# One matrix in place of two projections in the last attention of an eight-core kernel

### What is the reference?

```python
xn = layernorm(x)                                  # x: (8, 4096, 1024)
# s: attention over xn
qkv = xn @ W_qkv + b_qkv                           # W_qkv: (1024, 3072)
q, k, v = split(qkv, 3)
scores = einsum('bid,bjd->bij', q, k) / sqrt(1024 * 256)
scores = scores * band_mask                        # row i sees j in i-255 .. i
s = layernorm(einsum('bij,bjd->bid', scores, v)) * ln_w + ln_b   # (this layernorm has weight and bias)
g = silu(ffn(xn))      # two layers: local softmax attention of 8 heads, gated feed-forward
out = x + s * g
```

### What was edited?

W_qkv is packed so that Wq and Wk lie with the model's output dimension on the partitions. At the start of the stretch TensorE builds M = Wk Wq^T (16 groups) and the products of the weights with the biases (128 matmuls of two columns and one more). A block then has 17 steps: 8 groups for k' = x M plus a bias, one group for a one-row key term, 8 for v. The scores are k' times the raw x of the tile and the ones behind it, plus a one-row matmul of the key term with ones. Four buffers hold x blocks. The scores of the four tiles of a block stand in steps 12, 16, 20 and 24 counted from the block's start, the product with v one step later each; the last two lie in the next block's steps 3 and 7.

```diff
-    _tiles = [j for j in range(_tc * 4 - 2, _tc * 4 + 2) if j >= 0] + ([30, 31] if _tc == 7 else [])
-        S_AT[_tc * 24 + 17 + _i if _i < 4 else 176 + 4 * _i + 4] = _j
-        PV_AT[(_tc + 1) * 24 + 4 * _i] = _j
-NG = 9 * 24 + 12
+NGB = 17
+for _j in range(32):
+    S_AT[NGB * (_j // 4) + 12 + 4 * (_j % 4)] = _j
+    PV_AT[NGB * (_j // 4) + 13 + 4 * (_j % 4)] = _j
+NG = NGB * NTC + 20
 ...
+        for q in range(16):
+            pe_m3(pe, q)
+        pe_b3(pe)
         for G in range(NG):
-            tc, g = divmod(G, 24)
+            tc, g = divmod(G, NGB)
 ...
+    def pe_m3(pe, q):
+        kc, h = divmod(q, 2)
+        if q >= 6:
+            pe.wait_ge(v_m, q - 5)
+        for d in range(NKC):
+            mm = pe.matmul(out=PS[:, q % 6, :], lhsT=W3[:, 1, d, kc * 128:(kc + 1) * 128],
+                           rhs=W3[:, 0, d, h * 512:(h + 1) * 512],
+                           start=(d == 0), stop=(d == NKC - 1))
+        mm.then_inc(pe_m, 1)
+
+    def pe_b3(pe):
+        pe.wait_ge(v_b, 2)
+        for r in range(2):
+            for m in range(NKC):
+                for d in range(NKC):
+                    pe.matmul(out=PS[:, 6, 16 * r + 2 * m:16 * r + 2 * m + 2],
+                              lhsT=W3[:, r, d, m * 128:(m + 1) * 128], rhs=bqk[:, d, :],
+                              start=(d == 0), stop=(d == NKC - 1))
+        pe.matmul(out=PS[0:1, 6, 32:34], lhsT=bpb[:, 0:1], rhs=ones_m[:, 0:2],
+                  start=True, stop=True).then_inc(pe_m, 1)
 ...
         for kc in range(NKC):
-            if r < 2:
-                mm = pe.matmul(out=PS[:, n % 3, :], lhsT=W3[:, r, kc, m * 128:(m + 1) * 128],
-                               rhs=xnT[tc % 2][:, kc, :], start=(kc == 0), stop=(kc == NKC - 1))
+            if g < 8:
+                mm = pe.matmul(out=PS[:, n % 3, :], lhsT=Mt[:, kc, g * 128:(g + 1) * 128],
+                               rhs=xnT[tc % 4][:, kc, :], start=(kc == 0), stop=(kc == NKC - 1))
+            elif g == 8:
+                mm = pe.matmul(out=PS[0:1, n % 3, :], lhsT=we[:, kc:kc + 1],
+                               rhs=xnT[tc % 4][:, kc, :], start=(kc == 0), stop=(kc == NKC - 1))
 ...
     def pe_s3(pe, jj):
 ...
-        pe.wait_ge(a_q3, 16 * (min(jj + 2, 31) // 4 + 1))
+        pe.wait_ge(a_q3, 9 * (jj // 4) + 9)
+        pe.wait_ge(d_xn3[bq % 4], 16 * (bq // 4 + 1))
         if jj:
             pe.wait_ge(v_sT, jj)
         if t_before(jj):
             pe.wait_ge(a_si, t_before(jj))
 ...
+                    pe.matmul(out=PS[:, 7, a * 128:e * 128],
+                              lhsT=kT3[:, kc, b0 * 128:b0 * 128 + 128],
+                              rhs=xq[:, kc, q0:q0 + (e - a) * 128],
+                              start=(kc == 0), stop=False)
+                mm = pe.matmul(out=PS[:, 7, a * 128:e * 128],
+                               lhsT=erow[0:1, b0 * 128:b0 * 128 + 128],
+                               rhs=one[0:1, 0:(e - a) * 128], start=False, stop=True)
 ...
         for G in range(NG):
-            tc, g = divmod(G, 24)
-            if tc < NTC and g < 16:
+            tc, g = divmod(G, NGB)
+            if tc < NTC and g < 9:
                 act_q3(act, tc, g)
```

More of the change, by code:

```diff
@@ L61, in _pack_params @@
     Wq = np.asarray(inputs["L0_attn_W_qkv"], np.float32)
+    wt = np.stack([Wq[:, 0:D].T, Wq[:, D:2 * D].T, Wq[:, 2 * D:]])
     p["W_qkv"] = np.ascontiguousarray(
-        Wq.reshape(8, 128, 3, D).transpose(2, 1, 0, 3).reshape(3, 128, 8 * D))
+        wt.reshape(3, 8, 128, D).transpose(0, 2, 1, 3).reshape(3, 128, 8 * D))
     bq = np.asarray(inputs["L0_attn_b_qkv"], dtype=np.float32)
@@ L180, in groups_done @@
     return [c for c in range(8) if e[pos] < 22 * (c + 1) <= e[pos + 1]]
+NGB = 17
 PV_AT = {}
 S_AT = {}
-for _tc in range(NTC):
-    _tiles = [j for j in range(_tc * 4 - 2, _tc * 4 + 2) if j >= 0] + ([30, 31] if _tc == 7 else [])
-    for _i, _j in enumerate(_tiles):
-        S_AT[_tc * 24 + 17 + _i if _i < 4 else 176 + 4 * _i + 4] = _j
-        PV_AT[(_tc + 1) * 24 + 4 * _i] = _j
-NG = 9 * 24 + 12
+for _j in range(32):
+    S_AT[NGB * (_j // 4) + 12 + 4 * (_j % 4)] = _j
+    PV_AT[NGB * (_j // 4) + 13 + 4 * (_j % 4)] = _j
+NG = NGB * NTC + 20
 def last_s(it):
@@ L299, in build_program @@
     W3 = at("W3", [128, 3, NKC, D], BF16, R2)
-    xnT = [at(f"xnT{i}", [128, NKC, 512], BF16, R2 + 49152 + 8192 * i) for i in range(2)]
-    qT3 = at("qT3", [128, NKC, 768], BF16, R2 + 65536)
-    assert R2 + 77824 == o
-    kT3 = at("kT3", [128, NKC, 768], BF16, o)
-    v3 = [at(f"v3_{i}", [128, D], BF16, o + 12288 + 2048 * i) for i in range(8)]
+    xnT = [at(f"xnT{i}", [128, NKC, 512], BF16, R2 + off)
+           for i, off in enumerate((49152, 57344, 0, 8192))]
+    one = at("one", [128, 384], BF16, R2 + 16384)
+    erow = at("erow", [128, 768], BF16, R2 + 17152)
+    Mt = at("Mt", [128, NKC, D], BF16, R2 + 65536)
+    assert R2 + 77824 == o
+    kT3 = at("kT3", [128, NKC, 768], BF16, o + 4096)
+    v3 = [at(f"v3_{i}", [128, D], BF16, o + 16384 + 2048 * i) for i in range(6)]
+    bqk = at("bqk", [128, NKC, 2], BF16, 65600 + 3776)
+    bpr = at("bpr", [128, NKC], F32, 65600 + 3808)
+    bps = at("bps", [128, 1], F32, 65600 + 3840)
+    bpb = at("bpb", [128, 2], BF16, 65600 + 3872)
+    ub = at("ub", [128, NKC], F32, 65600 + 3904)
+    we = at("we", [128, NKC], BF16, 65600 + 3936)
+    eb = at("eb", [128, 1], F32, 65600 + 4000)
     sT3 = [at(f"sT3_{i}", [128, 384], BF16, o + 28672 + 768 * i if i < 5 else 65600 + 256)
@@ L347, in build_program @@
     d_W3 = [sem(f"d_W3{i}") for i in range(3)]
-    d_xn3 = [sem(f"d_xn3{i}") for i in range(2)]
+    d_xn3 = [sem(f"d_xn3{i}") for i in range(4)]
+    pe_m, v_m, v_b, v_bp, v_set = [sem(n) for n in ("pe_m", "v_m", "v_b", "v_bp", "v_set")]
     d_x2 = [sem(f"d_x2{i}") for i in range(3)]
@@ L518, in sp_prog @@
                          ).then_inc(d_x2[it], 16)
+        sp.wait_ge(pe_m, 17)
+        for tc in range(2, 4):
+            sp.dma_start(out=xnT[tc][:], in_=dr["xnTd"][tc]).then_inc(d_xn3[tc], 16)
         for G in range(NG):
-            tc, g = divmod(G, 24)
[L521 to L524, removed]
+            tc, g = divmod(G, NGB)
+            if g == 9 and 1 <= tc and tc + 3 < NTC:
+                sp.wait_ge(pe_bs, 4 * tc)
+                sp.dma_start(out=xnT[(tc + 3) % 4][:], in_=dr["xnTd"][tc + 3]
+                             ).then_inc(d_xn3[(tc + 3) % 4], 16)
             it = PV_AT.get(G - 6)
@@ L854, in pe_prog @@
         pe.wait_ge(v_yc, 128)
+        pe.wait_ge(d_W3[0], 64)
+        pe.wait_ge(d_W3[1], 64)
+        for q in range(16):
+            pe_m3(pe, q)
+        pe_b3(pe)
         for G in range(NG):
-            tc, g = divmod(G, 24)
+            tc, g = divmod(G, NGB)
             if tc < NTC:
@@ L864, in pe_prog @@
                 pe_s3(pe, S_AT[G])
-    def pe_proj(pe, tc, g):
[L867 to L870, removed]
+    def pe_m3(pe, q):
[7 more added lines that the diff above has]
+        mm.then_inc(pe_m, 1)
@@ L871, in pe_proj @@
+    def pe_proj(pe, tc, g):
+        n = tc * NGB + g
+        if g == 9 and tc == 0:
+            pe.wait_ge(d_W3[2], 64)
+        if g == 8 and tc == 0:
+            pe.wait_ge(v_set, 4)
         if g == 0:
-            pe.wait_ge(d_xn3[tc % 2], 16 * (tc // 2 + 1))
+            pe.wait_ge(d_xn3[tc % 4], 16 * (tc // 4 + 1))
+            if tc == 0:
+                pe.wait_ge(v_m, 16)
         if n >= 3:
-            tcp, gp = divmod(n - 3, 24)
-            if gp < 16:
-                pe.wait_ge(a_q3, tcp * 16 + gp + 1)
-            else:
-                pe.wait_ge(v_v3, tcp * 8 + gp - 15)
+            tcp, gp = divmod(n - 3, NGB)
+            if gp < 9:
+                pe.wait_ge(a_q3, tcp * 9 + gp + 1)
+            else:
+                pe.wait_ge(v_v3, tcp * 8 + gp - 8)
+        m = g - 9
@@ L883, in pe_proj @@
             else:
                 mm = pe.matmul(out=PS[:, n % 3, :],
-                               lhsT=xnT[tc % 2][:, kc, (m // 2) * 128:(m // 2) * 128 + 128],
+                               lhsT=xnT[tc % 4][:, kc, (m // 2) * 128:(m // 2) * 128 + 128],
                                rhs=W3[:, 2, kc, (m % 2) * 512:(m % 2) * 512 + 512],
@@ L892, in pe_s3 @@
         b0 = jj % 6
-        first = min(nb3, 6 - b0)
-        pe.wait_ge(a_q3, 16 * (min(jj + 2, 31) // 4 + 1))
+        first = min(nb3, 4 - jj % 4)
+        bq = (jj + nb3 - 1) // 4
+        pe.wait_ge(a_q3, 9 * (jj // 4) + 9)
+        pe.wait_ge(d_xn3[bq % 4], 16 * (bq // 4 + 1))
         if jj:
@@ L898, in pe_s3 @@
             pe.wait_ge(a_si, t_before(jj))
-        for c0, c1, q0 in ((0, first, b0), (first, nb3, 0)):
-            if c0 < c1:
+        for a, e in ((0, first), (first, nb3)):
+            if a < e:
+                xq = xnT[((jj + a) // 4) % 4]
+                q0 = ((jj + a) % 4) * 128
                 for kc in range(NKC):
[L902 to L905, removed]
+                    pe.matmul(out=PS[:, 7, a * 128:e * 128],
[5 more added lines that the diff above has]
```

(50 more changed lines are left out.)

### Where does the old version spend its time?

How to read it: one execution, slowest core, us unless ns; L and a number is a source line. 1 busy time by engine, 2 the same in 40 slices (tenths; PEclk the granted TensorE clock), 3 DMA queues, 4 the chain that set the end, 5 groups by cost and what they waited for, 6 DMA issues and landing times.

```text
span 3379.9 us, 47797 instructions; the slowest of 8 cores (3366.6 to 3379.9 us)
## 1 busy us (share of the span) xinstructions
PE 3110.6 (92%) x15626; PEld 1389.4 (41%) x15626; DVE 1543.0 (46%) x2335; ACT 1522.3 (45%) x2163; POOL 592.2 (18%) x649
## 2 busy tenths in 40 slices
PE   3598899999989999999999999999999999999996
PEld 1143334444433444344444444444444444444443
DVE  4443445454545444354444444444444442145656
ACT  3444354453535454434353535353535352164655
POOL 3130303121221304030303030303030300000000
PEclk8699999999999999999999999999999999999997
DMA  5689664737374746544333333333333337222223
GB/s 124 131 185 207 182 165 146 183 124 190 123 174 147 179 157 143 150 128 143 115 135 115 135 116 134 117 133 117 133 118 132 118 101 238 98 73 94 100 78 104
DMA packets 116350, 463.57 MB, mean 137 GB/s; under 512 B 12464, under 2 KB 20784, under 8 KB 108592
## 3 DMA queue, kind: packets, MB, share of 16 engines
q1 hardware_dynamic: 99744, 392.94, 34.9%
q0 software_dynamic: 12336, 52.90, 10.6%
q10 hardware_dynamic: 4032, 14.68, 1.2%
HBM read 470.43 MB, written 72.35 MB: 161 GB/s over the span
## 4 chain that ended last, share of the span: by engine, by line
PE 70%; DVE 9%; ACT 8%; issue 8%; DMA 5%; POOL 0%; DVEq 0%; ACTq 0%; POOLq 0%; SPq 0%
PE ps L670 31%; PE ps L695 9%; PE ps L881 7%; PE ps L778 6%; PE ps L758 4%; PE ps L791 4%; PE ps L884 3%; DVE efd L1320 2%; PE ps L739 2%; DVE o_asm L1301 2%; ACT pT L1030 2%; DMA w2sl<-w 1%; DMA w1sl<-w1s 1%; ACT rl L1041 1%; ACT rl L1040 1%
## 5 line engine op out<-in xcount | busy, mean ns | idle before, releaser
L670 PE MATMUL ps<-h2n,w1sl 128*128 128x512 bf16 x5504 | 1260.1, 383 | 31.3 <-ACT h2n L1070 21.3
L670 PEld LDWEIGHTS ps<-h2n,w1sl 128*128 128x128 bf16 x5504 | 534.6, 99 | 657.6 <-issue 61.6
L778 PE MATMUL ps<-ffn,w2sl 128*128 128x512 bf16 x2816 | 669.9, 381 | 14.0 <-DMA w2sl<-w 12.6
L1226 DVE SCALAR_TENSOR_TENSOR ffn<-ps,c_cols,gel 128x512 bf16<-128x512 f32 x336 | 252.1, 750 | 707.4 <-PE ps L670 547.3
L1012 ACT ACTIVATE gel<-ps,c_cols 128x512 bf16<-128x512 f32 x336 | 230.6, 686 | 443.0 <-PE ps L670 440.7
L778 PEld LDWEIGHTS ps<-ffn,w2sl 128*128 128x128 bf16 x2816 | 261.9, 98 | 332.3 <-issue 61.2
L1030 ACT ACTIVATE pT<-ps,negm 128x1024 bf16<-128x1024 f32 (+3 forms) x312 | 325.6, 1078 | 91.6 <-PE ps L739 91.4
L645 POOL TENSOR_TENSOR efp<-yh,rs 128x512 f32<-128x512 bf16 x48 | 75.9, 1580 | 1459.0 <-DVE nb L1417 1459.0
L586 POOL TENSOR_TENSOR t<-qc,tab 128x512 f32<-128x512 bf16 x128 | 162.6, 1271 | 600.0 <-ACT qc L943 376.4
L881 PE MATMUL ps<-xnT,W 128*128 128x512 bf16 x1024 | 230.8, 379 | 1.2 <-DVE yh L1309 1.2
L1291 DVE TENSOR_TENSOR pT<-pT,c_mask_pf 128x512 bf16<-128x512 bf16 (+1 forms) x312 | 113.5, 364 | 248.7 <-ACT pT L1030 247.6
(11 more groups left out here) (137 smaller groups left out, 3121.3 us busy)
## 6 DMA issues: line engine op xcount, KB each, us to landing
w1sl<-w1s SPq DMA_DIRECT2D x330, 512.0 KB, 3.9
w2sl<-w2s SPq DMA_DIRECT2D x120, 704.0 KB, 4.4
W<-wqks SPq DMA_DIRECT2D x45, 1024.0 KB, 8.7
x<-x SPq DMA_DIRECT2D x32, 512.0 KB, 3.6
out<-x SPq DMA_DIRECT2D x32, 512.0 KB, 2.6
xr<-x ACTq DMA_DIRECT2D x28, 512.0 KB, 5.0
w1sl<-w POOLq DMA_DIRECT2D x22, 512.0 KB, 10.2
w1s<-w1sl SPq DMA_DIRECT2D x22, 512.0 KB, 9.3
```

Of the source, the lines that this page charges most:

```text
L670: mm = pe.matmul(out=PS[:, 2 * (k % 2) + ga, :], lhsT=w1sl[K % 4][:, kc, ga * 128:(ga + 1) * 128], rhs=h2n[:, kc, :], start=(j == 0), stop ...
L778: mm = pe.matmul(out=PS[:, c % 2, :], lhsT=w2sl[C % 2][:, fk, :], rhs=ffn[:, fk, :], start=(fk == 0), stop=(fk == PAIRS - 1))
L1226: dve.scalar_tensor_tensor(out=ffn[:, k, :], in0=PS[:, 2 * (k % 2) + 1, :], scalar=b1_c(s // NW, 1, k), in1=gel[k % 2][:], op0=ALU.add, op ...
```

### What were the times without the change?

| what | value |
|---|---|
| median of 3 executions | 3388.38 us (3384.0 to 3568.58) |
| profiled execution, its own time | 3381.59 us |
| span of the slowest core in it | 3379.9 us (cores: 3366.6 to 3379.9) |
| TensorE busy over the span | 3110.6 us, 92% |
| VectorE, ScalarE busy | 1543.0 us, 1522.3 us |
| first matmul of the last stretch | at 2909.8 us |
| TensorE busy in 2950 to 3000, 3100 to 3150 | 50.0 and 49.3 of 50 us |
| TensorE busy in 3340 to 3380 | 15.0 of 40 us |

### What was predicted before the run?

TensorE was taken to set the last stretch's time: -57 us work, +61 waits, -5 gaps, -12 tail make -13 on 3388, so 3375, forecast as 3372 since small stalls may overlap. Range 3345 to 3392 us.

### What happened to the run time?

New time over old: 1.014, so slower.

The changed kernel is slower by 1.4%: the ratio of its time to that of the kernel before is 1.014, with a 95% interval of 1.0117 to 1.0163. Its executions took 3432.0, 3434.2 and 3434.8 us, those of before in the same comparison 3384.0 and 3388.4. (Executions in which one die ran at a low clock are left out of every ratio here; where they spoil a median, the other times are given instead.) The forecast was 3372 us, slightly faster.

A forecast was written before the change was run, and what follows sets the result against it.

The forecast's parts named there:

- 57 us of work: Last stretch, TensorE: 96.9 us of projection groups dropped, against 27.7 for M, 7.2 bias matmuls and 5.3 one-row matmuls added.
- 61 us of waits for the silu: Scores waiting for the previous tile's silu: steps 3 and 7, 14 times, 46 us; step 16, 8 times, 15 us.
- gaps of 5 us: Gaps in the last stretch before the change, taken as waits of the silu kind, about 5 us, counted as gone.
- the tail gains 12: After the last projection: three tiles instead of six, about 32 us instead of 49, 5 us of it TensorE work moved ahead.
- a late VectorE: VectorE reaches mask and reduction late, each tile waits another 1.2 us, about 3410 us; slower by over 2% given 0.02.
- an order of ScalarE that costs nothing: Case in which ScalarE's order in the new schedule adds no cost: 3320 us; faster by over 2% given 0.05.
- 4.97 less 3.9 plus 0.7: Step 16: reduction to next scores 4.97 us, TensorE work meanwhile 3.9, value eviction 0.7; about 1.85 us, 8 times.
- 5 us of tiles moved ahead: TensorE work of tiles moved from after the last projection to before it, 5 us of the tail's shortening.
- 0.16 had been reckoned: One-row matmul in each of 32 score tiles, taken as an eighth of 1.32 us, 5.3 us in all.
- the result of its walk: Walk along the chain of the three tiles left after the last projection: about 32 us instead of 49.

The follow-up runs named there:

- the kernel with full-width products: Changed kernel with its one-column group and one-row score matmul made 128 wide at the same streamed columns (key term computed wrongly): 3406.5 us, ratio 1.0072.

### Why was the prediction wrong?

The prediction said that TensorE sets the time of the last stretch, that the change takes 57 us of work from it, that the new schedule gives back 61 us of waits for the silu, that gaps of 5 us vanish and that the tail gains 12: 3375 by the sum, 3372 forecast. The measured time was 3434 us, a ratio of 1.014 (1.0117 to 1.0163).

**The main cause.** The scores of a tile and the silu of the tile before it share one PSUM bank, and the change put both in the same step, with ScalarE's eviction of that step's projection first. TensorE so stood still 62 us more than before in the stretch, and its clock, 1.00 throughout this stretch before, fell 17 times to the lower level (0.5, 1.2 GHz), 16 of them around the ends of these waits. The falls cost another 41 us, some 3 of them at the bias products, where there was no wait. Together that is 103 us against 47 us of work saved and 6 us in the tail. With ScalarE's silu issued one step earlier and ahead of the eviction, the kernel took 3329.5 us, 1.65% less than before (ratio 0.979 to 0.988), with a clock of 1.00; with 14 such waits put into the kernel before, and nothing of the new arithmetic, that kernel took 3460.6 us instead of 3381.0.

**The step that failed: every term was taken at the full clock.** The prediction took durations from rows with a clock of 1.00 and gave the waits only their own length. They had a second price, the greater part of 41 us of lower clock on core 5, and it alone turns a forecast of slightly faster into slower. The profile of before had the sign of it: in the tail, where TensorE waits between tiles, the granted clock was 0.60. The strongest way to slower that the prediction named, a late VectorE, did not happen: TensorE's waits for VectorE's masks in the stretch are 4.7 us in all, as against 4.6 before. For an order of ScalarE that costs nothing the prediction had 3320; with the silu moved the kernel took 3329.5.

**The waits for the silu: right in mechanism and size.** Forecast were 3.3 us in steps 3 and 7 and 1.85 in step 16 (its own numbers, 4.97 less 3.9 plus 0.7, give 1.77), 61 us; measured were waits of 3.26 to 3.42 and 1.7 to 2.4 us, 61.2 us in all. Step 12 was free of them, as forecast.

**The 5 us of gaps that were counted as gone stayed.** They were no waits for the silu but for VectorE's masks, 4.6 us before and 4.7 after. So the idle time grew by 62 us and not by 56.

**The work: 5 us less saved in the stretch than forecast, of two errors.** The prediction had 57 less 5 us of tiles moved ahead, so 52, against 47 measured. The bias products took 3.4 us and not 7.2. A score step with its one-row matmul took 1.66 us instead of 1.30, so 0.36 us more where 0.16 had been reckoned; in the 14 tiles whose scores are split in two it took 1.89 instead of 1.32. Over 29 tiles that is some 13 us instead of 5.

**The tail: forecast 49 to 32 us, measured 49.1 to 43.4.** With the silu issued earlier it was 36.1 us, so 7 of the 11 us missed were ScalarE's order again. A tile took 11.2 us there in the changed kernel, and TensorE ran it largely at the lower clock (six matmuls of 512 columns: 2.73 us, as against 1.31 at the upper one). Which share of the last 4 us is the clock's is open, as the prediction gave only the result of its walk.

### What carries over to other kernels?

A wait of TensorE in a dense stretch is to be priced twice: its own length, and the clock behind it. Here that was 1.7 or 3.4 us for each fall, and in sum two thirds of the waiting for the silu in the changed kernel (41 of 61 us), but under half in the kernel before with 14 waits added (22 of 48 us). Before work is moved in a static schedule, go through each engine's order at the new place: an operation that another engine waits for must not stand behind one that depends on what that engine has just finished. And when a change of arithmetic comes with a new schedule, time the two apart; here the kernel with the new arithmetic and the silu moved was 51.5 us faster than before, and one operation of ScalarE in the wrong place hid it.

### What did the runs show of the hardware?

The clock fell also where TensorE was not idle, at the 128 bias matmuls of two columns each. In the changed kernel on core 5 (timeline, then slices of 2 us):

```profile
2935.52 3.40 PE L900 MATMUL ps<-bqk,W 128*128 128x2 bf16 x128
2938.84 0.16 PE L903 MATMUL ps<-ones_m,bpb 128*1 128x2 bf16 x1
2938.94 5.30 PE L925 MATMUL ps<-xnT,Mt 128*128 128x512 bf16 x12
```

```profile
2937.00:2939.00 2.00, 2.00 (x77) 1.97 (x74) 0.00 (x0) 0.00 (x0) 0.00 (x0) 0.73 0.03 8
2939.00:2941.00 2.00, 2.00 (x6) 0.67 (x6) 0.52 (x4) 0.00 (x0) 0.00 (x0) 0.50 0.36 66
```

TensorE is busy for the whole of each slice, yet the clock is at 0.50 behind the bias products, and twelve 512-column matmuls take 5.30 us. In the four kernels that have these products the clock fell during them or within 1.5 us of their end on 26 of 32 cores, and nowhere in this stretch of the kernel before; no run left them out alone, so that they are the cause is likely and not shown. The products ran at 27 ns each (3.40 us for 128), half of what a 128-column transpose takes (56 ns).

A matmul with one row costs more than one with 128 rows at the end of a score group of 384 columns: 0.36 us as against 0.16, as the spacing to the next projection shows (1.66, 1.46, and 1.30 us without either). With two pieces, of 256 and 128 columns, it is 0.57 as against 0.16.

A wait of 2.5 to 2.7 us was enough for a fall in 8 of 14 cases (with the silu first in its step), and some waits of 3.3 or 3.4 us had no fall: one of 14 in the kernel before with the waits added, six of 14 in the kernel with full-width products; in the changed kernel all 14 had one. So a single wait's price can't be told ahead from its length. In sum the loss at the waits on core 5 was 42% to 47% of the waiting for the silu in three of the four kernels with such waits, and 67% in the changed one.

On cores 0 and 1 of the changed kernel's profile the granted clock also stayed at 0.81 or below for some 160 us of the stretch, and their stretch is 5 to 15 us longer than those of the other cores. The cause is open; the other six cores have nothing of it, and it does not set the measured time: the two executions beside it took as long, with a mean clock of 0.960 to 0.965 on every core.
